# Feed-forward tiles in another order of PSUM banks, with the wait for the attention copy at the last one

### Which function is being tuned?

```python
xn = _layernorm(x, axis=-1)                       # x: (4, 512, 128)
s = _L0_attn_ref(xn, Wq, Wk, Wv, Wo, bo)          # linear attention, 64 heads of 64
g = _silu(_L0_ffn_ref(xn, ...))                   # the gate: two layers of
#   x = x + local_attention(l2norm q, l2norm k, v) @ wo        8 heads, window 64
#   h = layernorm(shift_token(x)) @ w1 + b1;  a, g = split(h)  hidden size 341
#   x = x + (a * gelu(g)) @ w2 + b2
x = x + s * g
```

### What was edited?

The second and the third hidden tile swap banks, so that the attention outputs' bank comes last. The general wait at the end of every step for the copied outputs (and for the second half of the probabilities) is removed. The wait for the copy is put where bank 6 is next written: at the last hidden tile, at the second half of the `w2` projection, at the second half of the `wo` projection, and at the next `times_values`.

```diff
-        H_BANKS = (F_BANK, O_BANK, PT_BANK + 1)
+        H_BANKS = (F_BANK, PT_BANK + 1, O_BANK)
...
             def times_values(n):
                 pe.wait_ge(first_kept, n + 1)
                 pe.wait_ge(second_kept, n + 1)
+                if n:
+                    pe.wait_ge(ot_ready, n)
...
                 for b in (1, 0):
+                    if b == 0:
+                        pe.wait_ge(ot_ready, min(UT * (u + 2) + 3, TILES))
                     last = shifted(u, w2[:, layer], lambda b, f: ffn[:, f, b, :], rows, b)
...
-            def hidden(u, part, filled):
+            def hidden(u, part, filled, tiles):
 
                 layer = unit_place(u)[0]
                 for f, (f0, m) in enumerate(HID_TILES):
+                    if f == NF - 1:
+                        pe.wait_ge(ot_ready, tiles)
                     nc.tensor.matmul(psum[0:m, H_BANKS[f], :], ...
...
-                if is_tile(s):
-                    pe.wait_ge(second_kept, s + 1)
-                    pe.wait_ge(ot_ready, s + 1)
...
                 if unit_of(s, "wo") is not None:
+                    pe.wait_ge(ot_ready, min(s + 1, TILES))
                     project_attention(unit_of(s, "wo"), 0)
...
-                    hidden(unit_of(s, "a"), 0, a_filled)
+                    hidden(unit_of(s, "a"), 0, a_filled, min(s + 1, TILES))
...
-                    hidden(u, 1, g_filled)
+                    hidden(u, 1, g_filled, min(s + 1, TILES))
```

### Where does the old version spend its time?

How to read it: one execution, slowest core, us unless ns; L and a number is a source line. 1 busy time by engine, 2 the same in 40 slices (tenths; PEclk the granted TensorE clock), 3 DMA queues, 4 the chain that set the end, 5 groups by cost and what they waited for, 6 DMA issues and landing times.

```text
span 896.6 us, 37594 instructions
## 1 busy us (share of the span) xinstructions
PE 807.0 (90%) x16968; PEld 612.8 (68%) x16968; DVE 656.3 (73%) x1212; ACT 535.8 (60%) x1267; POOL 394.1 (44%) x480
## 2 busy tenths in 40 slices
PE   2688889999899999987889999999999999999976
PEld 1354545555555555553788989889898898988865
DVE  6778779888888888754568485784857858487587
ACT  2566687776778787864642735536364463644635
POOL 7665656555566666610044226062260712507110
PEclk9889999999999999999989999999999999999999
DMA  7007000000000000000610000000000000000000
GB/s 240 1 2 291 16 1 26 24 25 2 14 1 1 1 2 2 2 1 1 162 39 4 4 15 4 4 16 4 16 4 4 16 4 16 5 4 16 4 16 8
DMA packets 14512, 22.80 MB, mean 25 GB/s; under 512 B 3684, under 2 KB 11664, under 8 KB 13840
## 3 DMA queue, kind: packets, MB, share of 16 engines
q1 hardware_dynamic: 14352, 20.40, 7.3%
HBM read 19.34 MB, written 1.05 MB: 23 GB/s over the span
## 4 chain that ended last, share of the span: by engine, by line
PE 47%; DVE 2%; ACT 1%; issue 1%; DMA 1%; SPq 0%; ACTq 0%
PE psum L1535 20%; PE psum L1589 10%; PE psum L1544 9%; PE psum L1573 7%; DVE v_s L1441 1%; PE psum L1559 1%; ACT wo_sb L1378 1%; DMA o_s<-in_L_attn_Wo 1%; ACT o_s L1380 0%; DVE o_s L1466 0%; DVE recip L1455 0%; ACT denom L1363 0%; ACT q_s L1356 0%; SPq L1302 0%; ACT y_sb L1371 0%
## 5 line engine op out<-in xcount | busy, mean ns | idle before, releaser
L1535 PE MATMUL psum<-xn_t,lin_w 128*64 128x128 f16 x6144 | 191.5, 221 | 3.7 <-issue 3.3
L1535 PEld LDWEIGHTS psum<-xn_t,lin_w 128*64 128x64 f16 x6144 | 177.1, 111 | 17.8 <-issue 17.1
L1323 POOL TENSOR_TENSOR k_acc<-k_acc,v_s 128x1024 f32<-128x1024 f32 x49 | 115.9, 2364 | 43.8 <-ACT v_s L1350 38.6
L1391 ACT ACTIVATE lin_w<-o_s 128x256 f16<-128x256 f32 x256 | 89.6, 411 | 66.9 <-PE psum L1589 65.1
L1477 DVE TENSOR_TENSOR lin_w<-o_s,lin_w 128x256 f16<-128x256 f32 x256 | 93.0, 418 | 41.3 <-ACT lin_w L1391 41.3
L539 ACT ACTIVATE prob<-psum,negmax,rn 128x128 f32<-128x128 f32 x256 | 113.1, 465 | 4.3 <-POOL negmax L424 2.4
L1589 PE MATMUL psum<-wo_sb,lin_w 64*128 64x256 f16 (+1 forms) x2048 | 100.8, 246 | 3.1 <-DVE lin_w L1477 3.1
L1288 POOL TENSOR_TENSOR y_sb<-y_sb,y_low 128x256 f32<-128x256 f32 x7 | 5.1, 734 | 220.5 <-ACT y_low L1371 220.5
L1441 DVE TENSOR_TENSOR v_s<-psum,k_sum 128x1024 f32<-128x1024 f32 x64 | 78.4, 1224 | 18.3 <-PE psum L1535 17.5
L1466 DVE TENSOR_TENSOR o_s<-psum,recip 128x512 f32<-128x512 f32 x128 | 88.5, 691 | 4.4
L1544 PE MATMUL psum<-xn_t,lin_w 128*128 128x256 f16 x768 | 90.4, 276 | 1.0 <-PEq L154 1.0
(11 more groups left out here) (165 smaller groups left out, 1342.6 us busy)
## 6 DMA issues: line engine op xcount, KB each, us to landing
o_s<-in_L_attn_Wo SPq DMA_DIRECT2D x16, 256.0 KB, 6.7
lin_w<-in_L_attn_Wq SPq DMA_DIRECT2D x1, 2048.0 KB, 7.7
lin_w<-in_L_attn_Wk SPq DMA_DIRECT2D x1, 2048.0 KB, 13.1
lin_w<-in_L_attn_Wv SPq DMA_DIRECT2D x1, 2048.0 KB, 17.5
lin_w<-in_L_attn_Wo SPq DMA_DIRECT2D x4, 512.0 KB, 3.3
wqkv_sb<-in_L_ffn_wqkv SPq DMA_DIRECT2D x2, 768.0 KB, 5.0
lin_w<-in_L_attn_x SPq DMA_DIRECT2D x2, 512.0 KB, 6.2
lin_w<-rotary SPq DMA_DIRECT2D x1, 1024.0 KB, 7.5
```

The lines of the kernel that those rows point to most:

```text
L1323: nc.gpsimd.tensor_tensor(k_acc[:, :, :], k_acc[:, :, :], k_parts[n], ALU.add).then_inc(k_added, 1)
L1391: nc.scalar.activation(o_half(c, piece, HIGH), o_piece(piece), ACT.Copy).then_inc(o_high, 1)
L1535: last = nc.tensor.matmul(by_head(kind, g)[h * HALF:(h + 1) * HALF, n, :], weight(WEIGHT[kind], i, a), xn_t[:, b, t, h, :], start=(k == 0) ...
```

### How fast was the old version?

| | before |
|---|---|
| time, median of 3 | 900.35 us |
| profiled execution: its time / span | 898.37 us / 896.6 us |
| TensorE busy | 807.0 us (90%) |
| VectorE busy | 656.3 us (73%) |
| ScalarE busy | 535.8 us (60%) |
| GpSimd busy | 394.1 us (44%) |
| from 200 to 300 us: TensorE, VectorE, ScalarE, GpSimd busy | 93.08, 85.92, 77.02, 62.47 us |
| the same stretch: granted TensorE clock | 1.00 |

### What was predicted before the run?

In the gate stage TensorE and VectorE were taken to hand each other the lead inside every step. Savings of 5.5 us plus some 0.8 us, less half a microsecond, made 5.8 us: 900.35 to 894.5 us, range 891.5 to 898.5.

### What happened to the run time?

Run time stayed within half a per cent, down by 0.49%.

The changed kernel takes 897.33 us (median of 16 runs, 888.48 to 899.9), the kernel before in the same comparison 900.92 us (897.55 to 903.22). The ratio is 0.9951, with a 95% interval of 0.9935 to 0.9966: 0.5% faster, which is 4.4 us, or 3.1 to 5.9 us. (The medians themselves lie 3.6 us apart.)

The account below looks back on a forecast made before the run.

Parts of the forecast that it names:

- The steps on the wait and on the path: Gate stage: TensorE idles 1.77 us before the hidden product, 14.0 us over 11 places; most of this is off the path.
- the sum: Gate stage: 11 places times 0.5 us, some 0.8 us near its end, half a microsecond off; 5.8 us saved.
- Most of the removed idle time is off the path: Steps with a feed-forward product: TensorE, free up to 1.8 us earlier, must still wait until VectorE takes all three tiles.
- the train itself: VectorE's three hidden tiles: 2.46 us shrinks to about 1.9 us, at 0.57 us from one start to the next.
- 0.5 us at each place: Gate stage, 11 places: the shorter train saves 0.5 to 0.55 us on both engines, 5.5 us in sum.
- 0.8 us near the stage's end: One more place near the gate stage's end, where VectorE waits for TensorE, should give some 0.8 us.
- Nothing from the `w2` steps: Second feed-forward projection: a gain of about 0.2 us goes into the wait for ScalarE that follows.
- cut into more and shorter pieces: Strongest way to end slower: TensorE's clock drops in shorter idle pieces, 0.3 us in 12 places, 904 us; slower 0.04.

Follow-up runs that it names:

- the `g` steps alone: The change, with the copy wait put back ahead of the first hidden tile in the steps with `a`; 892.96 us, ratio 0.9917 to the kernel before.
- the `a` steps alone: The change, with the copy wait put back ahead of the first hidden tile in the steps with `g`; 899.43 us, ratio 0.9979 to the kernel before.
- the second trace of the change: Trace from a repeat of the changed kernel, not edited; 898.57 us, ratio 0.9959 to the kernel before.

### Why was the prediction right, and what it left out?

The prediction said 894.5 us, 5.8 us less, with a range of 891.5 to 898.5; measured were 897.33 us and 3.1 to 5.9 us less. Direction and range held, and 5.8 us lies just inside what was measured. The steps on the wait and on the path held in the main; the sum had no term for the clock, and that it came out near all the same is partly luck, as the last paragraphs show.

**The main cause.** The gain comes from VectorE's train of three hidden tiles, which no longer waits for TensorE between its instructions: 2.05 us in place of 2.46 us in a `g` step. With the wait put back ahead of all hidden tiles, and all else of the change kept, the kernel took 901.83 us, a ratio of 0.9987 (0.9962 to 1.0012) to the kernel before: no gain can be told from zero. In two units of four steps without any fall of the clock it is plain: 90.42 us before, 88.13 us with the change, 90.58 us with the wait put back.

**Most of the removed idle time is off the path.** The prediction said that of the 1.77 us ahead of the hidden product only some 0.5 us count, since TensorE has to wait for VectorE's last tile anyway. That held: 1.33 us of idle time came back behind the next transposes. What it had too short is the train itself, 2.05 us where about 1.9 us was forecast: the 0.57 us from one start to the next was the step from another instruction to the train, while the three tiles take 0.68 us each (a third of 2.05).

**0.5 us at each place.** The average held nearly (0.57 us), the parts did not: over the same two units without any fall of the clock, the `g` steps alone saved 0.40 us each and the `a` steps alone 0.70 us each; both together 1.15 us a unit. The train of an `a` step gives about the same as that of a `g` step (2.05 us in place of 2.40 us). In these units only 0.72 to 0.76 us of idle time stood ahead of the product, so the saving does not grow with it. The other 0.30 us of an `a` step lie between the variance and the spreading of the deviation (in one unit 11.43 us before, 11.12 us after): ScalarE copies the turned queries 0.33 us ahead of the variance's start, where before it waited 0.81 us for them and copied them 0.07 us behind it, and so is earlier with the exponentials that stand ahead of the deviation's matrix. That this is the way of the 0.30 us is read from the traces and not tested; the prediction had not seen it.

**0.8 us near the stage's end.** There VectorE waits for TensorE. The prediction gave one more place there 0.8 us. From the seventh to the eighth centring (the product that stands once in each of the 8 units) it takes 0.94 us less (33.45 to 32.51 us); only 0.02 us are left without the early `g` tile. This term was right.

**Nothing from the `w2` steps.** The prediction let their 0.2 us go into the wait for ScalarE that follows; with the wait put back ahead of the hidden tiles, but still out of these steps, two units took 90.58 us, against 90.42 us before. That held.

**The step that was missing: the clock.** The sum had no term for it; a fall of the clock stood only among the ways to end slower, as idle time "cut into more and shorter pieces" that costs 0.3 us in each of 12 places. It came, but otherwise: in few places and with a larger price. Behind two of the variance products (near 203 and 251 us) the granted clock went to its lower level in each of three traces that had the whole change around them. With the 1.33 us ahead of the variance filled by extra products, the clock stayed at 1.00 from 126 to 400 us, and the three units from the second to the fifth centring, in which these falls stand, took 138.39 us in place of 140.15 us: 1.8 us for two falls. From the second to the eighth centring the change would save 5.5 us (2.3 in those three units with the clock held up, 2.3 in the next two, 0.9 up to the eighth); the two falls take 1.8 us of it back. But the pause alone does not make a fall: behind a third variance, near 155 us, these traces have none, and with the early tiles in the `a` steps only, of the same three pauses only the first was followed by one. Nor is the one-column product shown to matter: nobody tested it by itself, and with the wait ahead of all hidden tiles a fall came behind 2.56 us of idle time ahead of a product of 512 columns. The Trainium skill, "TensorE: Matmul & The Clock Gate", section "A second HAM failure mode: psum-queue depth-cycling", tells of a kernel in which short idle times between groups of matmuls bring the clock down again and again; by that rule every one of the ten pauses that the change leaves between 100 and 380 us is a candidate, and the traces agree only in part, since the same 1.33 us ahead of the output projection with 257 columns left the clock at 1.00 (207 to 251 us).

**The larger part of the clock's balance lies elsewhere.** From the first to the second centring both traces of the change take 3.3 us longer than the kernel before (48.8 against 45.49 us), as the clock there is 0.57 from 104 to 112 and from 118 to 126 us, against 0.79 and 1.00; the last part of the stage takes 3.4 us longer. In the second trace of the change these 6.7 us cancel all that it gains: 2.0 us up to the first centring, 3.8 us from the second to the eighth and 1.0 us behind the stage, and both spans are 896.6 us. (The traced execution of the kernel before, 898.37 us, is a quick one: the median is 900.92 us.) Over many executions the balance is better than in these traces. In one comparison the mean granted clock of the whole execution, averaged, was 0.979 in 29 executions of the kernel before, 0.978 in 12 of the change and 0.981 in 12 with the pauses ahead of the variance filled. So the change loses little clock against the kernel before on average, and how many of the 4.4 us measured are owed to the denser train and how many to falls in other places, the totals do not tell; the term of the sum is borne out by the stretches without falls.

**What stays open.** At the end of the stage, from about 404 us, the instructions and most of their idle times (0.8 to 0.9 us) are those of before; yet both traces of the change show two falls there (26.0 us against 22.6), and the trace before shows none. With extra products at these places (the pauses shrank to 0.50 us or less, but for one of 0.79 us) it took 22.96 us and the kernel 893.47 us, a ratio of 0.9912 where the change alone has 0.9951 and 0.9959; so the idle time probably takes part. That kernel has a fall right behind the stage instead, from 428 to 432 us, where the traces of the change have none. Why idle time costs clock in one kernel and not in the other, the runs do not show. The same holds for the part between the first and the second centring, and for the first 92 to 94 us, which differ by 2.4 us between kernels with the same instructions there. For this reason the 892.96 us of the kernel with the `g` steps alone, 5.6 us below the whole change in the same comparison, are not all owed to its two missing falls behind the variance: of 7.0 us between the two traces, 3.4 us stand at the stage's end and 2.4 us before the first centring. It is the better kernel all the same, as far as 6 executions say: a ratio of 0.9917 (0.9888 to 0.9947).

### What carries over to other kernels?

When a wait is moved behind work that can go ahead, ask what the other engine does next: here 0.8 to 1.8 us of idle time on TensorE, used for early work, gave 0.4 to 0.7 us, mostly the part by which the consumer's train of instructions became denser, and the rest only moved the idle time. Then look at the granted clock behind the idle time at its new place, and in the rest of the stage too: a pause of 1.33 us was followed by a fall at some places and not at others, and the largest losses here stood in parts where the change had not added any idle time. Compare stretches in which the granted clock is 1.00 in both traces before judging a change of half a per cent, and do not read such a change from one trace of each.

### What did the runs show of the hardware that I had not expected?

- More work was faster: two extra products of 512 columns in an idle time of 1.33 us took three units from 140.15 to 138.39 us, because the clock stayed up.
- Idle time is not enough for a fall: 2.50 us ahead of a hidden product left the clock at 1.00 in the kernel before; 2.56 us at the same place in another kernel were followed by a window of 0.72.
- Some falls keep to a place in the work: in both traces of the change they come at 203 and near 250 us, and in a kernel that runs that part 4 us earlier at 199 and 247 us, each time right behind the same variance products. Yet the times of the change still spread over 11 us (888.48 to 899.9), and between kernels with the same instructions in the first 90 us the early falls come at other places.
